# Two-layer decoder on one core: refined scores turned after the product, running maximum in PSUM, scatter moved a stage on, spare identity products on TensorE

**Trace summary.** The page is one execution under the profiler, slowest core; times in us unless marked ns, Lnnn a source line. Parts: engine busy times, 40 slices in busy tenths (PEclk is TensorE's granted clock), DMA queues, the critical chain, the costliest instruction groups (busy, mean ns, idle before and its releaser), DMA issues. The chain is left out here.

```text
span 3279.0 us, 46218 instructions
## 1 busy us (share of the span) xinstructions
PE 2606.2 (79%) x15944; PEld 1838.9 (56%) x15944; DVE 1767.0 (54%) x3588; ACT 1422.7 (43%) x3203; POOL 956.2 (29%) x920
## 2 busy tenths in 40 slices
PE   3969889945888889856888889856888899739994
PEld 2547466733456456633456566633456566529994
DVE  4653466744644467744644467634644467635555
ACT  4634255424534355424534355424543455416662
POOL 1026312221026312211035322211045222127772
PEclk8979899977969999967878999957889999869997
DMA  2003000000003000000003000000012000017774
GB/s 80 1 30 132 0 1 1 1 20 14 20 23 119 1 1 1 1 20 14 20 31 111 0 1 1 1 20 14 20 47 95 0 1 1 1 57 237 222 221 127
DMA packets 87059, 140.34 MB, mean 43 GB/s; under 512 B 30283, under 2 KB 49429, under 8 KB 85793
## 3 DMA queue, kind: packets, MB, share of 16 engines
q1 hardware_dynamic: 81392, 125.34, 12.3%
q0 software_dynamic: 5440, 12.10, 1.2%
HBM read 124.95 MB, written 12.60 MB: 42 GB/s over the span
## 5 line engine op out<-in xcount | busy, mean ns | idle before, releaser
L1807 POOL TENSOR_TENSOR work<-work,KF 128x512 f32<-128x512 f32 x160 | 203.0, 1269 | 691.3 <-PE ps L1864 690.1
L1887 PEld LDWEIGHTS ps<-W2B,work 128*128 128x128 f32 x2560 | 302.6, 194 | 124.9 <-ACT work L2015 91.5
L1130 PE MATMUL ps<-parts 128*128 128x512 f32 x1440 | 351.5, 406 | 23.7 <-DVE work L1304 16.1
L1887 PE MATMUL ps<-W2B,work 128*128 128x64 f32 x2560 | 324.4, 281 | 14.0 <-DVE work L2063 14.0
L1130 PEld LDWEIGHTS ps<-parts 128*128 128x128 f32 x1440 | 280.7, 197 | 96.9 <-issue 37.5
L1137 POOL TENSOR_TENSOR parts<-work,parts 128x256 fp32r<-128x256 f32 (+1 forms) x252 | 283.9, 1141 | 62.6 <-ACT parts L1580 42.2
L2015 ACT ACTIVATE work<-work 128x512 f32<-128x512 f32 x320 | 195.2, 629 | 217.6 <-DVE work L2085 217.4
L2085 DVE TENSOR_TENSOR work<-ps,TB 128x512 f32<-128x512 f32 x320 | 205.2, 681 | 93.5 <-PE ps L1877 92.8
L1877 PE MATMUL ps<-work,W1S 64*128 64x512 f32 x640 | 180.7, 640 | 17.1 <-DVE work L2085 17.1
L2073 DVE TENSOR_TENSOR work<-work 128x512 f32<-128x512 f32 x144 | 183.9, 1277 | 1.7
L1825 PE MATMUL ps<-work,XT 128*128 128x512 f32 x384 | 175.2, 616 | 2.7 <-ACT XT L263 2.7
(11 more groups left out here) (297 smaller groups left out, 5232.4 us busy)
## 6 DMA issues: line engine op xcount, KB each, us to landing
work<-in_w_e_dram SPq DMA_DIRECT2D x184, 256.0 KB, 3.3
work<-in_w_e_dram SPq DMA_DIRECT2D x40, 768.0 KB, 4.4
work<-in_w_qkv_dram SPq DMA_DIRECT2D x4, 3072.0 KB
work<-gates_dram SPq DMA_DIRECT2D x32, 256.0 KB, 3.5
tokens_dram<-X SPq DMA_DIRECT2D x8, 512.0 KB, 3.7
work<-results_dram SPq DMA_DIRECT2D x8, 512.0 KB, 5.5
work<-in_x_dram SPq DMA_DIRECT2D x5, 512.0 KB, 5.4
R<-in_ctx_dram SPq DMA_DIRECT2D x4, 512.0 KB, 4.1
```

The lines of the kernel that those rows point to most:

```text
L1130: last = pe.matmul(out, self.W[a][slot][:, at(k):at(k) + P], rhs(b, k), start=start and n == 1, stop=stop and n == 3 * len(ks))
L1807: pool.tensor_tensor(SC[:, 8 * g:8 * g + 8], SC[:, 8 * g:8 * g + 8], core.KF[:, v // 4:v // 4 + 8], ALU.add).then_inc(kf, 1)
L1887: last = pe.matmul(ps[5][:, o:o + 64], HG[:, (2 * n + hf) % 4, (3 - j) * P:(4 - j) * P], core.W2B[:, :], start=True, stop=True)
```

**Timings so far.**

| | before |
|---|---|
| median of 3 runs | 3260.49 us (3250.9 to 3291.0) |
| profiled execution | 3280.87 us, span 3279.0 us |
| mean granted TensorE clock | 0.873 |
| TensorE busy (matmul) | 2606.2 us, 79% of the span |
| VectorE busy | 1767.0 us, 54% |
| ScalarE busy | 1422.7 us, 43% |
| GpSimd busy | 956.2 us, 29% |

**Task.**

```python
# L1_attn_ref, H = 16 heads, D = 64
scores = jnp.einsum('bhid,bhjd->bhij', q, k) * scale
kerple = -p * jnp.log1p(a * dist[None])
attn_t = jnp.transpose(scores, (0, 2, 3, 1))
combined = jnp.concatenate([attn_t, kerple_t], axis=-1)
hdn = jax.nn.gelu(jnp.dot(combined, w1) + b1, approximate=False)
refined = jnp.transpose(jnp.dot(hdn, w2) + b2, (0, 3, 1, 2))
scores = scores + kerple[None] + refined
weights = jax.nn.softmax(jnp.where(causal, scores, -jnp.inf), axis=-1)
out = jnp.einsum('bhij,bhjd->bhid', weights, v)
...
# L1_ffn_ref
g = jax.nn.softmax(h @ Wr, axis=-1)
top2_w, top2_idx = jax.lax.top_k(g, 2)
...
```

**Modification.** It does three things. The refined product swaps its operands: the second weights are now the stationary operand and the hidden values the moving one, each half of the positions going to one half of the partitions. ScalarE copies the result to SBUF, TensorE turns it, and VectorE adds it to the scores one group later; the running maximum is kept in a PSUM bank. The scatter of the token numbers is issued in the next attention stage (the first round writes to spare rows) and, for the last sequence, at the start of the experts. In waits of several stages TensorE multiplies an identity matrix with itself into a bank that holds nothing needed.

```diff
+def scatter_ids(core, pool):
+    for k in range(2):
+        for t in range(TT):
+            pool.indirect_dma_start(core.dram["ids1"][:, :], bass.IndirectOffsetOnAxis(core.slot[:, k, t:t + 1], 0),
+                                    core.ids[:, k, t, :], None).then_inc(core.scattered, 16)
+
+def spare(core, pe, bank, n):
+    for _ in range(n):
+        pe.matmul(core.ps[bank][:, :], core.ident_bf[:, :], free(core.ident_bf[:, :], (0, TT), (1, P)), start=True, stop=True)
+
+def spare_in_norm(core, pe, norm, bank):
+    for t in range(TT):
+        pe.wait_ge(norm.var_ready, t + 1)
+        spare(core, pe, bank, 3)
+    pe.wait_ge(norm.rstd_ready, TT)
+    spare(core, pe, bank, 4)
+    pe.wait_ge(norm.x_ready, 2)
+    spare(core, pe, bank, 3)
...
             pool.memset(Q3[:, :, :, :, 48:64], 0.0).then_inc(zeroed, 1)
+            scatter_ids(core, pool)
...
+            pool.wait_ge(core.scattered, SCATTERED * b + SCATTERED)
...
             context_gates(pe, core, 0, ps[1]).then_inc(cg, 1)
+            pe.wait_ge(raw, TT)
+            spare(core, pe, 0, 5)
+            pe.wait_ge(absph, TT)
+            spare(core, pe, 0, 6)
...
-        @block.gpsimd
-        def _(pool):
-            pool.wait_ge(slotted, 2)
-            for k in range(2):
-                for t in range(TT):
-                    pool.indirect_dma_start(d["ids1"][:, :], bass.IndirectOffsetOnAxis(core.slot[:, k, t:t + 1], 0),
-                                            core.ids[:, k, t, :], None).then_inc(core.scattered, 16)
-            pool.wait_ge(core.scattered, SCATTERED * b + SCATTERED)
... 
+                    if i == 0 and p == 1:
+                        sp.wait_ge(core.scattered, SCATTERED * (B + 1))
+                        slots(0)
...
+            scatter_ids(core, pool)
             gather(0)
...
-    GM = PR[:, 2, :].rearrange("p (b h j) -> p b h j", h=H1, j=4)
+    GM = ps[1][:, :].rearrange("p (b h j) -> p b h j", h=H1, j=4)
...
+    RF = a.take(2, S)
...
                 pe.wait_ge(gl, 2 * n + 2)
                 if n >= 1:
+                    pe.wait_ge(rfc, n)
+                for hf in range(2):
+                    last = pe.matmul(ps[5][64 * hf:64 * hf + 64, :], core.W2B[:, :], HG[:, (2 * n + hf) % 4, :],
+                                     start=True, stop=True)
+                last.then_inc(l2, 1)
+
+            def turn_refined(it, g):
+                n = base[it] + g
+                pe.wait_ge(rfc, n + 1)
+                if n >= 1:
                     pe.wait_ge(fa, n)
                 for j in range(4):
-                    for hf in range(2):
-                        o = (8 * j + 4 * hf) * H1
-                        last = pe.matmul(ps[5][:, o:o + 64], HG[:, (2 * n + hf) % 4, (3 - j) * P:(4 - j) * P],
-                                         core.W2B[:, :], start=True, stop=True)
-                last.then_inc(l2, 1)
+                    last = pe.transpose(ps[0][:, j * P:(j + 1) * P], RF[:, n % 2, (3 - j) * P:(4 - j) * P], core.ident[:, :])
+                last.then_inc(rft, 1)
...
                         refine(it, g - 1)
+                    if g >= 2:
+                        turn_refined(it, g - 2)
                 refine(it, last_group(it))
+                turn_refined(it, last_group(it) - 1)
+                turn_refined(it, last_group(it))
+                spare(core, pe, 2, 3)
+                pe.wait_ge(fa, base[it + 1])
+                spare(core, pe, 2, 5)
+                pe.wait_ge(mx, it + 1)
+                spare(core, pe, 2, 2)
...
+            def copy_refined(it, g):
+                n = base[it] + g
+                act.wait_ge(l2, n + 1)
+                if n >= 2:
+                    act.wait_ge(rft, n - 1)
+                act.copy(RF[:, n % 2, :], ps[5][:, :]).then_inc(rfc, 1)
...
-                dve.wait_ge(l2, n + 1)
+                dve.wait_ge(rft, n + 1)
                 dve.wait_ge(kf, n + 1)
                 c = SC[:, 8 * g:8 * g + 8]
-                dve.tensor_tensor(c, ps[5][:, :].rearrange("p (b h j) -> p b h j", h=H1, j=4), c, ALU.add).then_inc(fa, 1)
+                dve.tensor_tensor(c, ps[0][:, :].rearrange("p (b h j) -> p b h j", h=H1, j=4), c, ALU.add).then_inc(fa, 1)
...
-                    if g >= 1:
-                        add_refined(it, g - 1)
                     if g >= 2:
-                        running_max(it, g - 2)
+                        add_refined(it, g - 2)
+                    if g >= 3:
+                        running_max(it, g - 3)
+                add_refined(it, last_group(it) - 1)
                 add_refined(it, last_group(it))
+                running_max(it, last_group(it) - 2)
```

More of the change, by code:

```diff
@@ L299, in setup @@
     loads = [
-        (core.ident[:, :], d["ident"]), (belowf, d["below"]), (core.next_slot[:, :], d["first_slot"]), (core.next_id[:, :, :], d["first_id"]), (d["ids1"].rearrange("(p r) o -> p (r o)", p=P), d["no_ids"]), (maskTf, d["maskT"]), (core.WA[:, :, :], d["wa"].rearrange("(c p) n -> p c n", p=P)),
+        (core.ident[:, :], d["ident"]), (belowf, d["below"]), (core.next_slot[:, :], d["first_slot"]), (core.next_id[:, :, :], d["first_id"]), (d["ids1"][0:SLOTS].rearrange("(p r) o -> p (r o)", p=P), d["no_ids"]), (maskTf, d["maskT"]), (core.WA[:, :, :], d["wa"].rearrange("(c p) n -> p c n", p=P)),
         (core.WOA[:, :, :], d["woa"].rearrange("(c p) n -> p c n", p=P)), (lamr, d["lambda"].partition_broadcast(P)),
@@ L374, in _ @@
                     dve.wait_ge(loaded, n_loads)
+                    dve.tensor_copy(core.ids[:, :, :, :], free(core.next_id[:, :, :], (1, 2 * TT), (0, 2)))
+                    own(dve, dve.tensor_scalar(core.gate2[:, :, :], core.next_id[:, :, :], float(SLOTS), None, ALU.add))
+                    dve.tensor_copy(core.slot[:, :, :], core.gate2[:, :, :])
                     dve.tensor_copy(core.ident_bf[:, :], core.ident[:, :])
@@ L510, in _ @@
             context_gates(pe, core, 0, ps[1]).then_inc(cg, 1)
+            pe.wait_ge(raw, TT)
+            spare(core, pe, 0, 5)
+            pe.wait_ge(absph, TT)
+            spare(core, pe, 0, 6)
+            pe.wait_ge(lnp, 1)
+            spare(core, pe, 0, 5)
+            pe.wait_ge(lnp, TT)
+            spare(core, pe, 0, 7)
+            pe.wait_ge(amp_ready, TT)
+            spare(core, pe, 0, 10)
+            pe.wait_ge(ssq, 1)
+            spare(core, pe, 0, 3)
+            pe.wait_ge(rn, 1)
+            spare(core, pe, 0, 6)
+            pe.wait_ge(scaled, 1)
+            spare(core, pe, 0, 4)
             for t in range(TT):
@@ L560, in _ @@
             scores(1)
+            spare(core, pe, PB[2], 5)
             for m in range(PAIRS + 1):
@@ L579, in _ @@
                 last.then_inc(y, 1)
+            spare_in_norm(core, pe, norm, 0)
         @block.scalar
@@ L796, in _ @@
             last.then_inc(gates, 1)
+            spare(core, pe, 7, 5)
+            pe.wait_ge(absf, 1)
+            spare(core, pe, 7, 9)
+            pe.wait_ge(lnf, 1)
+            spare(core, pe, 7, 11)
             pe.wait_ge(rows, 1)
@@ L846, in _ @@
             values(NH - 1)
+            spare(core, pe, 7, 4)
+            pe.wait_ge(hr, NH)
+            spare(core, pe, 7, 5)
+            pe.wait_ge(hn, NH)
+            spare(core, pe, 7, 5)
+            spare_in_norm(core, pe, norm, 7)
         @block.scalar
@@ L1224, in _ @@
             combine.pe(pe)
+            spare_in_norm(core, pe, combine.norm, 0)
         @block.scalar
@@ L1352, in _ @@
             last.then_inc(logits, 1)
+            pe.wait_ge(shifted, 1)
+            spare(core, pe, 4, 5)
+            pe.wait_ge(exped, 1)
+            spare(core, pe, 4, 8)
             pe.wait_ge(picked, 1)
@@ L1363, in _ @@
             last.then_inc(counted, 1)
+            pe.wait_ge(slotted, 2)
+            spare(core, pe, 4, 6)
         @block.scalar
@@ L1479, in _, with number, slots @@
             expert, first = [], []
-            def load(i):
+            def number(i):
                 first.append(sp.value_load(TABLE[0:1, 0, i:i + 1], min_val=0, max_val=SLOTS - BLOCK))
                 expert.append(sp.value_load(TABLE[0:1, 1, i:i + 1], min_val=0, max_val=E1 - 1))
+            def slots(i):
                 if i >= ID_SLOTS:
@@ L1504, in results @@
                         "(t p) d -> p t d", p=P)).then_inc(got[q], 16)
-            for i in range(3):
-                load(i)
+            number(0)
             for i in range(BLOCKS + 1):
@@ L1511, in _ @@
                         weights(i, p, RAW1, u_in, ul, d["w1_e1"])
+                    if i == 0 and p == 1:
+                        sp.wait_ge(core.scattered, SCATTERED * (B + 1))
+                        slots(0)
+                        for j in range(1, 3):
+                            number(j)
+                            slots(j)
                     if p == 1 and i + 3 < BLOCKS:
-                        load(i + 3)
+                        number(i + 3)
+                        slots(i + 3)
                     if i >= 1:
```

(10 more changed lines are left out.)

**Estimate beforehand.** The prediction took stage times as the bound, with VectorE's chain full and TensorE nearly full in the refinement. Gains of 32 (refinement), 43 (scatter) and 32 (spare products) made 3260 - 107, or 3153 us, range 3085 to 3215.

**After the run.** The edit saved 3.0% of the run time.

The changed kernel took 3163.97 us (median; 3161.14 to 3167.01), against 3256.05 us before: ratio 0.9695, 95% interval 0.9651 to 0.9739. The profiled execution took 3167.01 us with a span of 3165.1 us; the mean granted TensorE clock rose from 0.873 to 0.947. The execution of the kernel before that was profiled, 3280.87 us, is 24.8 us longer than the median, so gains read from its stages come out larger than those of the whole times.

A forecast was written before the change was run, and what follows sets the result against it.

The forecast's parts named there:

- refinement: In the refined attention: 0.35 us off each of 40 groups less 6 us of ends, 8 us a round, about 32 us.
- scatter: End of routing: moved beside the next stage's projections, some 12 us a round back, less about 5 us: 43 us.
- spare products: Around the change of rounds, granted clock 0.68: holding it speeds products behind the waits, 8 us a round, 32 us net.
- VectorE's chain: In a refinement group: bias add 1.28, refined add 0.69 and maximum 1.70 us fill about 3.4 us; PSUM takes 1.0 off.
- The forecast group time: In the refinement after the change: TensorE and the ring through ScalarE hold a group at about 3.0 to 3.1 us.
- the end of each tile: End of each query tile's refinement: one more pipeline step, costing about 1.5 us.
- the loss ahead of the experts: Ahead of the experts: the moved scatter costs about 5 us, taken off its gain.
- The other side: Refinement groups: extra turn and copy add 0.6 us each (96 us), spare products eat scatter's gain: about 3320 us; slower 0.04.
- the ring through ScalarE's copy: In a refinement group: with one more ScalarE copy, about 0.6 us, it and TensorE hold the group at 3.0 to 3.1 us.

**Why the prediction came out right in the sum, and wrong in its parts.**

The forecast was 3153 us, in a range of 3085 to 3215, as 3260 less 32 (refinement) less 43 (scatter) less 32 (spare products). The time is 3164. The main cause of the gain is not the refinement but the other two: with the refinement alone the kernel took 3253.0 us beside 3261.8 before; with the scatter moved as well 3182.6; with all spare products but those at the end of a query tile 3114.2; with those too, the change, 3164.0. The four steps are -9, -70, -68 and +50 us, 97 us in all; beside its own runs of the kernel before (3256.05 us) the change gained 92.

- **Refinement, said to give 32 us.** It gave 9 us (5 to 20 by the interval). The step that failed is the first one: that VectorE's chain, with a maximum of 1.70 us, held the group (its three operations add up to 3.67 us, but overlap at their edges in the rows and fill 3.43). With only the maximum put into PSUM its time fell to 0.69 us, and the group stayed at 3.43 us, with VectorE free for 6.1 us of a stretch of 25 and TensorE busy for all of it. With the maximum back in SBUF in the changed kernel the time was 3160.4 us, and the groups lost only some 2.4 us a round. So TensorE held the group: its product of 2.00 us had to go, and did, to 1.08 us plus 0.66 us for the turn. The forecast group time, 3.0 to 3.1 us, and the end of each tile, about 1.5 us longer, were right: 3.09 us, and 8.7 against 6.9 us. So the size was right in the stage: profiled, the attention alone was 26 to 28 us shorter. Most of that does not show in the whole time. Beside the profile with only the maximum moved, whose 3264.0 us are near the median of the kernel before, the mLSTM is 20.8 us longer, and the runs had a lower granted clock than the kernel before (0.867 to 0.873 against 0.871 to 0.884); an mLSTM stage took 53.5 us at a mean clock of 0.76 and 62.1 at 0.64. That the mLSTM gives the gain back rests on one profile of each kernel, and why the clock falls there is open.
- **Scatter, said to give 43 us.** It gave 70 us by the whole times, 58 us by the stages; in the profiles the other 12 us lie in the mLSTM. The mis-sized term is the wait after the last DMA was issued: GpSimd's last issue ended at 735.94 us and the next stage began at 747.46. The forecast gave back 12 of the 21.6 us from the first scatter to the next stage and so left 9.6, but the change of stage needs only 1.7 us (from the end of the last store's issue at 731.85 to 733.53 after the change). So a round gained 18 us and not 12. And the loss ahead of the experts, put at 5 us, did not come: the last stretch became 6 us shorter.
- **Spare products, said to give 32 us net.** They gave 18.6 us net by the medians, with intervals that overlap, as a gain of 68 and a loss of 50, which are both clear of the noise and neither of which I had sized. The forecast placed the gain at the change of rounds, where the clock did rise from 0.68 to 0.86; the attention that starts there became only 8.5 us shorter. Most of the gain is the mLSTM, which I had not named: its products ran at a granted clock of 0.50 for over 20 us (1.2 GHz, with TensorE busy for 9.68 to 10.00 of each 10 us) after some 7 us of near idleness, and run at 1.00 in the same stage when the wait is filled; the eight stages fell from 460.0 to 404.8 us. Single profiles differ, but not by that much: the four kernels without spare products there took 451.7 to 472.5 us for the eight stages, the four with them 401.7 to 418.9. By the Trainium skill, "TensorE: Matmul & The Clock Gate", section "What's actually happening", activity releases a throttle of which 1.2 GHz is the default; the rows agree on the two levels. Put into the mLSTM alone, 25 products a stage made the kernel 30 us faster. The loss is the wait for the maximum that was put in front of the output projection: 3.62 us of projection that used to run beside the maximum stood behind the wait in TensorE's program and came after it, and the first exponential, which needs it, came 6.2 us after the maximum began; with this wait and its products taken out it came 1.9 us after, and the kernel took 3114.2 us.
- **The other side** (an extra 0.6 us a group, 3320 us) did not come: the group is 3.09 us with the extra copy and turn in it, and TensorE is busy for 19.84 of 20 us there (590 to 610 us), so the ring through ScalarE's copy does not hold it.

That the total was right is luck: a gain too small in the forecast, the scatter's, stood against two that were too large.

**What to carry to other kernels.**

A product that only keeps the clock up pays where the engine has no work that it could do in that wait (68 us here). The wait put in front of it holds back everything behind it, so real work that could run goes first (50 us lost here). When two engines both seem full in a repeating group, look for a group in which one of them has less to do: if the period does not move there, the other sets it. A gain in one stage can be lost in another through the clock, so it is checked by the whole time, and a single profile is set beside the spread of the runs. And the cost of a DMA at the end of a stage is its issue and its completion, so it is read from the last issue to the next stage's first instruction, against a stage change without it.

**What the runs showed of the hardware that was not expected.**

- An elementwise maximum of 128x512 on VectorE took 1.70 us from two SBUF operands beside GpSimd's add, 0.68 us without one beside it, and 0.69 us beside the same add when one operand and the result lay in PSUM. By the Trainium skill, "SBUF — State Buffer", section "SBUF: two separate sides", VectorE and GpSimd share a pair of ports as an exclusive lock, which a VectorE operation with two SBUF inputs can want; the rows nearly agree: the maximum that began 0.12 us after the add (609.02 and 608.90 us) ended 0.55 us after the add's end, a little less than the 0.68 us that it takes alone.
- TensorE stayed at 1.2 GHz from 900 to 920 us of the kernel before although it was busy for 19.68 of these 20 us by the profile.
- Eight scatters of 128 rows each held the end of a stage for about 10 us after the last was issued (an estimate, 11.52 us less the 1.7 us of the stage change itself); by the trace they landed 3.3 to 10.3 us after their issue.
- A pair of 512-column products, each on its own half of the partitions, took 1.08 us; the eight products of 64 columns that they replace, 2.00 us.
